# Reordering VectorE and TensorE at the join of two batches in a windowed-ratio kernel

### What does this kernel compute?

```python
def window_ratio(x):                       # x: 2 x 128 x 128 x 192, float32
    w0, w1, w2 = 1, 5, 20                  # windows over rows, columns, channels
    s = box_sum(x, 2, w1)
    num = box_sum(s * s, 3, w2)
    d = box_sum(box_sum(x * x, 2, w1), 3, w2)
    denum = d * norm[None, :, :, None]     # norm: how many columns a window holds
    return nan_to_num(num / denum, nan=1.0)

def gn(v, G=32, eps=1e-5):                 # per image and per group of 6 channels
    m, s = mean(g), var(g)                 # over rows, columns and the group's channels
    return (g - m) / sqrt(s + eps)

out = x + window_ratio(gn(x))
```

### What does the change do?

In duo 29 VectorE's late statistics are split: the mean is spread behind t1 as before, but the deviations, their squares and the sums come behind ratio 29 instead of ahead of t2 29. In duo 30 TensorE runs N 30 ahead of U 32, and the variance matmuls behind U 32 instead of ahead of N 30; S 32 runs behind D 31 instead of ahead of it. The small results of the late variance move from the columns beside N to the columns beside S, with waits that fit this place. ScalarE squares S 31 ahead of the centred input of duo 32, and takes the square roots for the scale in duo 31 instead of 30. VectorE's refinement of the root and the spread of the scale move from behind ratio 30 to behind t1 31.

```diff
@@ -141,14 +141,14 @@
 
 
         means_ps = D[:, 1, 0:6 * GROUPS].rearrange("p (g t k) -> p g t k", g=GROUPS, t=2)
-        beside = [N[:, i, PCOLS:512] for i in range(DUO)]
         mean_ps = [D[:, 1, 6 * GROUPS:7 * GROUPS], U[:, 1, PCOLS:PCOLS + GROUPS]]
         var_wide_ps = D[:, 0, 0:CHUNKS * 128].rearrange("p (j w) -> p j w", j=CHUNKS)
-        var_ps = [var_wide_ps[:, :, 0], beside[1][:, GROUPS:GROUPS + CHUNKS]]
+        beside_s = [S[:, i, PCOLS:512] for i in range(DUO)]
+        var_ps = [var_wide_ps[:, :, 0], beside_s[0][:, GROUPS:GROUPS + CHUNKS]]
 
         dev = [N[:, 0, 0:GROUPS * TRIPLES[0]].rearrange("p (g t) -> p g t", g=GROUPS),
                U[:, 0, 0:GROUPS * TRIPLES[1]].rearrange("p (g t) -> p g t", g=GROUPS)]
-        m2_sum = [D[:, 0, CHUNKS * 128:CHUNKS * 128 + GROUPS], beside[1][:, 2 * GROUPS:3 * GROUPS]]
+        m2_sum = [D[:, 0, CHUNKS * 128:CHUNKS * 128 + GROUPS], beside_s[1][:, 2 * GROUPS:3 * GROUPS]]
         offsets_wide_ps = N[:, 1, 0:CHUNKS * 128].rearrange("p (j w) -> p j w", j=CHUNKS)
         offsets_ps = offsets_wide_ps[:, :, 0:COEFS]
 
@@ -161,9 +161,9 @@
         padded, ends, heads, of_20 = (padded_0, padded_1), (end_0, end_1), (head_0, head_1), (of_20_0, of_20_1)
         rows_of = lambda line: line[:, 0:PAIR * PITCH].rearrange("p (r c) -> p r c", r=PAIR)[:, :, 0:C]
         squares_ps = U[:, 1, 0:PADDED]
-        group_var_ps = beside[1][:, 3 * GROUPS:4 * GROUPS]
-
-        root_ps, newton_ps = S[:, 1, PCOLS:PCOLS + GROUPS], S[:, 1, PCOLS + GROUPS:PCOLS + 2 * GROUPS]
+        group_var_ps = beside_s[0][:, 0:GROUPS]
+
+        root_ps, newton_ps = beside_s[1][:, 0:GROUPS], beside_s[1][:, GROUPS:2 * GROUPS]
 
         first_loaded = sem("first_loaded")
         loaded0 = [sem(f"loaded0_{j}") for j in range(LOADS)]
@@ -184,12 +184,14 @@
         offsets_in_psum = sem("offsets_in_psum")
         ssq_ready = sem("ssq_ready")
         var_in_psum = sem("var_in_psum")
+        late_var_in_psum = sem("late_var_in_psum")
         mean_ready = sem("mean_ready")
         dev_used = sem("dev_used")
         b20_ready = sem("b20_ready")
         inv_ready = sem("inv_ready")
         group_var_ready = sem("group_var_ready")
         root_ready = sem("root_ready")
+        root_refined = sem("root_refined")
         scale_ready = sem("scale_ready")
         scaled_ready = sem("scaled_ready")
         squares_ready = sem("squares_ready")
@@ -651,17 +653,21 @@
                 else:
                     take_root(n)
                     square_root(n)
+                if n == VAR_AT + 1:
+                    square_box(n - 1 + BOX_AHEAD)
+                    act.wait_ge(group_var_ready, 1)
+                    nc.scalar.activation(root_ps, dev_sum[:, :], ACT.Abs_reciprocal_sqrt)
+                    nc.scalar.activation(mean_sum[:, :], dev_sum[:, :], ACT.Abs_reciprocal_sqrt).then_inc(root_ready, 1)
                 if n + BOX_AHEAD < TOTAL:
                     keep_u(n + BOX_AHEAD)
+                if n == MEAN_AT:
+                    square_box(n + BOX_AHEAD)
                 if n + SQUARE_AHEAD < TOTAL:
                     square_xc(n + SQUARE_AHEAD)
                 if summed(n + SQUARE_AHEAD):
                     square_line(n + SQUARE_AHEAD)
-                square_box(n + BOX_AHEAD)
-                if n == VAR_AT:
-                    act.wait_ge(group_var_ready, 1)
-                    nc.scalar.activation(root_ps, dev_sum[:, :], ACT.Abs_reciprocal_sqrt)
-                    nc.scalar.activation(mean_sum[:, :], dev_sum[:, :], ACT.Abs_reciprocal_sqrt).then_inc(root_ready, 1)
+                if n not in (MEAN_AT, VAR_AT):
+                    square_box(n + BOX_AHEAD)
 
             store_last_pair(act, 1, last_stored)
 
@@ -708,8 +714,10 @@
                     pe.wait_ge(t1_ready, SWAPPED)
                 else:
                     pe.wait_ge(s2_ready, n)
+                if n == VAR_AT + BOX_AHEAD:
+                    pe.wait_ge(group_var_ready, 1)
                 if n == VAR_AT + BOX_AHEAD + 1:
-                    pe.wait_ge(scale_ready, 1)
+                    pe.wait_ge(root_refined, 1)
                 box5(S, xc_of(n), b5).then_inc(s_ready, 1)
 
             def box_u(n):
@@ -752,8 +760,6 @@
                     pe.wait_ge(ratio_ready, n)
                 else:
                     pe.wait_ge(edges_ready, 2)
-                if n == VAR_AT:
-                    average_squares(1)
                 box20(n_bank(n), s2_of(n), batch(n), DUO, tail_n_ready if in_tail(n) else None).then_inc(n_ready, 1)
 
             def average_block(j):
@@ -811,6 +817,14 @@
                 if n == 0 or n == DUOS:
                     pe.wait_ge(b20_ready, batch(n) + 1)
                 sum_d(n)
+                if n == VAR_AT:
+                    sum_n(n)
+                    box_u(n + BOX_AHEAD)
+                    pe.wait_ge(s2_ready, n + BOX_AHEAD)
+                    average_squares(1).then_inc(late_var_in_psum, 1)
+                    continue
+                if n == VAR_AT + 1:
+                    box_s(n + BOX_AHEAD - 1)
                 if n + BOX_AHEAD < TOTAL:
                     box_u(n + BOX_AHEAD)
                 sum_n(n)
@@ -864,10 +878,14 @@
                 dve.wait_ge(late_mean_in_psum, 1)
                 dve.wait_ge(xc_ready, DUOS)
                 spread_mean(1)
+
+            def deviate_late():
+
                 deviate(1, late_dev[:, :, :])
                 link(deviate(1, dev[1]))
                 squares = nc.vector.tensor_tensor(late_dev[:, :, :], late_dev[:, :, :], dev[1], ALU.mult)
                 squares.then_inc(dev_used, 1)
+                dve.wait_ge(s2_ready, MEAN_AT + BOX_AHEAD + 1)
                 sum_m2(1)
                 dve.wait_ge(dev_used, 1)
                 sum_squares(1, late_dev[:, :, :])
@@ -892,12 +910,13 @@
 
             def scale_late_bands():
 
+                dve.wait_ge(late_var_in_psum, 1)
                 link(fold_variance(1))
+                fold_group_variance()
                 for j in range(CHUNKS):
                     cols = slice(SPAN_AT[j], SPAN_AT[j + 1])
                     ins = nc.vector.tensor_scalar(b20[:, cols], b20[:, cols], inv_var[:, j:j + 1], None, ALU.mult)
                 ins.then_inc(b20_ready, 1)
-                fold_group_variance()
 
             def fold_group_variance():
 
@@ -911,7 +930,9 @@
                 link(nc.vector.tensor_tensor(newton_ps, root_ps, dev_sum[:, :], ALU.mult))
                 link(nc.vector.tensor_tensor(newton_ps, newton_ps, root, ALU.mult))
                 link(nc.vector.tensor_scalar(newton_ps, newton_ps, -0.5, 1.5, ALU.mult, ALU.add))
-                link(nc.vector.tensor_tensor(root, newton_ps, root, ALU.mult))
+                ins = nc.vector.tensor_tensor(root, newton_ps, root, ALU.mult)
+                ins.then_inc(root_refined, 1)
+                dve.wait_ge(root_refined, 1)
                 dve.wait_ge(stored[0], 16 * (HALF // 2 + 1))
                 for r in range(PAIR):
                     ins = nc.vector.tensor_copy(scale_c[:, r * C:(r + 1) * C].rearrange("p (g c) -> p g c", g=GROUPS),
@@ -1045,6 +1066,7 @@
             dve.wait_ge(raw_kept, RAW_DUOS)
             mend_edges(STEP_DUOS, RAW_DUOS - STEP_DUOS)
 
+            behind_t1 = {MEAN_AT: spread_late, VAR_AT + 1: spread_scale}
             unmeasured = [(j, g) for j in range(len(LATE_SETS)) for g in range(GROUPS)]
             for n in range(TOTAL - TAIL):
                 if n == JOIN_AT:
@@ -1063,10 +1085,10 @@
                     more = n < SWAPPED and n % SET_MORE == 0
                     arrived = arrived[:(SET_DUO if n < SWAPPED else SET_LATE_DUO)[j] + more]
                     unmeasured = unmeasured[len(arrived):]
-                quotient(n, arrived, behind_t1=spread_late if n == MEAN_AT else None,
+                quotient(n, arrived, behind_t1=behind_t1.get(n),
                          before_ratio=scale_late_bands if n == VAR_AT else None)
-                if n == VAR_AT:
-                    spread_scale()
+                if n == MEAN_AT:
+                    deviate_late()
             for n in range(TOTAL - TAIL, TOTAL):
                 quotient_by_pairs(n)
```

### What does the profiler show before the change?

One profiled execution on the slowest core, in us unless ns is written; L12 is line 12 of the kernel. 1 busy time (PEld: TensorE's weight loads), 2 busy tenths in 40 slices (PEclk: granted clock), 3 DMA queues, 4 the chain that ended last, 5 costly groups with the idle time before them and its releaser, 6 DMA issues.

```text
span 361.6 us, 7728 instructions
## 1 busy us (share of the span) xinstructions
PE 345.0 (95%) x2810; PEld 334.4 (92%) x2810; DVE 316.7 (88%) x663; ACT 271.3 (75%) x407; POOL 267.7 (74%) x217
## 2 busy tenths in 40 slices
PE   3999989999999999999999999999999999999991
PEld 3999979999999999999998999999999999999981
DVE  1999985666899999899997999999999999999984
ACT  1555548989899999889956777777877777778761
POOL 5000036787888888888757899999999999999833
PEclk9999999999999999999999999999999999999998
DMA  7999500389989986222222054777777676777779
GB/s 239 327 328 327 176 2 0 92 235 282 276 280 276 282 267 202 87 89 89 87 89 84 5 133 87 176 174 176 169 165 165 162 166 153 156 154 159 166 173 273
DMA packets 70837, 62.63 MB, mean 173 GB/s; under 512 B 1424, under 2 KB 66960, under 8 KB 70800
## 3 DMA queue, kind: packets, MB, share of 16 engines
q1 hardware_dynamic: 66208, 50.14, 44.8%
q0 software_dynamic: 4320, 11.80, 18.4%
q10 hardware_dynamic: 272, 0.20, 0.2%
HBM read 25.17 MB, written 25.17 MB: 139 GB/s over the span
## 4 chain that ended last, share of the span: by engine, by line
PE 76%; ACT 5%; DVE 2%; issue 1%; POOL 1%; POOLq 0%; DVEq 0%; ACTq 0%
PE N L687 24%; PE U L678 16%; PE S L678 13%; PE D L687 12%; PE D L743 5%; PE S L687 5%; ACT xs L592 2%; ACT xc L556 1%; ACT q L610 1%; ACT u L573 1%; POOL xs L464 1%; POOLq L102 0%; ACT b_r L644 0%; DVE xs L992 0%; DVE ratio L981 0%
## 5 line engine op out<-in xcount | busy, mean ns | idle before, releaser
L678 PE MATMUL S<-b,xs 128*128 128x128 f32 x564 | 72.0, 278 | 5.8 <-DMA xs<-x 5.8
L472 POOL TENSOR_TENSOR xs<-xs,ratio 128x768 f32<-128x768 f32 x32 | 58.4, 1824 | 25.8 <-DVE ratio L981 25.8
L678 PEld LDWEIGHTS S<-b,xs 128*128 128x128 f32 x564 | 68.2, 194 | 5.9 <-issue 5.8
L456 POOL TENSOR_TENSOR xs<-xs,mean_c 128x768 f32<-128x768 f32 x31 | 64.6, 2085 | 0.0
L973 DVE SCALAR_TENSOR_TENSOR N<-N,q 128x768 f32<-128x768 f32 x62 | 59.4, 958 | 2.9 <-PE N L687 2.3
L456 POOL TENSOR_TENSOR xc<-xs,mean_c 128x768 f32<-128x768 f32 x31 | 56.8, 1832 | 2.2 <-PE U L678 2.2
L610 ACT ACTIVATE q<-D 128x768 f32<-128x768 f32 x48 | 38.9, 810 | 24.1 <-PE D L743 13.7
L616 ACT ACTIVATE q<-q 128x768 f32<-128x768 f32 x62 | 52.3, 844 | 2.0
L687 PE MATMUL N<-b_r,xs 128*128 128x138 f32 (+2 forms) x384 | 52.4, 285 | 0.2 <-DVE ratio L981 0.2
L687 PE MATMUL N<-b,xs 128*128 128x138 f32 x372 | 50.0, 283 | 0.0
L687 PEld LDWEIGHTS N<-b_r,xs 128*128 128x128 f32 x384 | 48.4, 190 | 1.0 <-issue 0.4
(11 more groups left out here) (118 smaller groups left out, 657.6 us busy)
## 6 DMA issues: line engine op xcount, KB each, us to landing
out<-xs SPq DMA_DIRECT2D x31, 768.0 KB, 5.0
xs<-x SPq DMA_DIRECT2D x18, 768.0 KB, 5.4
xs<-xs POOLq DMA_DIRECT2D x30, 384.0 KB, 4.1
xs<-x SPq DMA_DIRECT2D x7, 1536.0 KB, 15.1
out<-xs SPq DMA_DIRECT2D x1, 384.0 KB, 5.2
out<-xs ACTq DMA_DIRECT2D x1, 192.0 KB, 4.6
out<-xs SPq DMA_DIRECT2D x1, 192.0 KB, 4.2
```

The lines of the kernel that those rows point to most:

```text
L456: nc.gpsimd.tensor_tensor(pairs(xc_of(n)), pairs(x_flat(n)), mean, ALU.subtract)\
L472: nc.gpsimd.tensor_tensor(x_flat(n), x_flat(n), ratio_of(n), ALU.add)\
L678: mm = nc.tensor.matmul(bank[:, i, chunk], rows[:, at:at + 128], weights[:, :], start=True, stop=True)
```

### What were the times without the change?

| | before |
|---|---|
| median of 3 runs | 364.08 us (363.99 to 364.29) |
| span of the profiled execution | 361.6 us |
| busy TensorE matmul (PE) | 345.0 us, 95% |
| busy TensorE weight load (PEld) | 334.4 us, 92% |
| busy VectorE (DVE) | 316.7 us, 88% |
| busy ScalarE (ACT) | 271.3 us, 75% |
| busy GpSimd (POOL) | 267.7 us, 74% |
| share of PE in the chain that ended last | 76% |

### Did it help?

The edit hardly moved the run time (-0.37%).

The changed kernel takes 362.85 us (median of 5 runs, 362.79 to 362.96), against 363.99 us for the kernel before beside it (363.93 to 364.29). The ratio is 0.9963, with a 95% interval of 0.9952 to 0.9974: faster by 0.37%, a gain between 0.9 and 1.7 us (the two medians lie 1.14 us apart). The span of the profiled execution went from 361.6 to 360.4 us.

What follows compares the result with a forecast made beforehand. The prediction took TensorE to bound the kernel at the join, standing still twice there. Its terms, 0.39 + 0.57 + 0.1 - 0.1, gave a gain of about 0.95 us: 363.15 us, range 362.8 to 363.8.

Steps and rivals of the forecast that it cites:

- VectorE's order: VectorE at the join: with t2 and ratio 29 right behind the mean copies, ratio 29 ends at 191.22 us, not 193.48.
- TensorE's order: TensorE at the join: N 30 runs at once behind D 30 and fills the time in which U 32's squares arrive.
- 0.39 and 0.57 us: TensorE's two waits, U 32 for ScalarE's second square (0.39) and N 30 for ratio 29 (0.57), both forecast to go.
- Those matmuls are only moved: The variance matmuls, placed behind U 32, find their input there; no gain or loss was counted for them.
- the sum of about 0.95 us: Forecast gain on TensorE at the join: 0.39 + 0.57 + 0.1 - 0.1 us, expected to reach the end.
- Half of S 33's 0.2 us: S 33, held by the scale's spread, took 1.54 us, some 0.2 too long; half of that was counted as gained.
- The loss of N 30 right behind ratio 29: N 30 behind D 30 on TensorE: runs at once or loses about 0.1 us, since ratio 29 ends just then.
- The waits for the group variance and for the root: S 32's group variance forecast a few tenths of a microsecond ahead of D 31's end; S 33's refined root about as close.

### Why the direction was right and the size too small

The cause of the gain is that TensorE, which bounds the kernel, no longer stands still at the join. From the end of D 30 to the end of S 33 it needed 11.98 us before and 10.81 after, and from there it runs without a gap to the last duos in both, so the span fell by the same 1.2 us (361.6 to 360.4).

- **VectorE's order was read rightly.** The prediction put the end of ratio 29 at 191.22 us, just as D 30 ends; it ended at 191.12. With the deviations put back ahead of it, in the otherwise changed kernel, the time was 367.31 us, worse than before the change (ratio 1.0093): TensorE stood still for 2.92 us, and a fall of its granted clock to 0.50 behind that cost another 1.48. N 30 right behind D 30 is only worth having with the early ratio.
- **TensorE's order was read rightly.** The prediction let N 30 fill the time in which U 32's operands arrive, and counted 0.39 and 0.57 us as gone; both went. With U 32 put back ahead of N 30 alone, U 32 waited 1.03 us for VectorE to be done with its tile, and the time was 363.83 us (ratio 0.9993). Each of the two exchanges needs the other. What ScalarE's new order and the new place of the sums contribute was not separated by a run.
- **"Those matmuls are only moved" was the step that failed.** The prediction gave the variance matmuls the same cost in their new place, and it read the idle 0.57 us as a wait of N 30, when it lies ahead of these matmuls, which then ran first behind it. Those by channel cost 0.80 us before and 0.56 after, 0.24 us that the sum of about 0.95 us left out. They were dear because they were the first behind a standstill, and not by their place: with the deviations left out of the kernel before, so that nothing made them wait, they took 0.56 us in the old place.
- **Half of S 33's 0.2 us was counted, and all of it came:** 1.54 to 1.34 us. With S 33 of the kernel before waiting for the refined root instead of the spread behind it, it also took 1.34. The prediction's half, for a wait that it held for close, was 0.10 us too little: the root is refined 0.55 us ahead of S 33's turn.
- **The loss of N 30 right behind ratio 29 was put at 0.1 us, a guess that no row gave, and was about 0.2:** 1.67 us against 1.45. With one mean copy left out, ratio 29 came 0.42 us ahead of its turn instead of 0.16, and N 30 took 1.45. The remaining 0.07 us, a product right behind the small variance matmuls, only passed from N 30 (1.52 us before) to D 31.

So the sum was 0.39 + 0.57 + 0.24 + 0.20 - 0.22 = 1.18 us instead of 0.95. That the two lie no further apart is in part luck: 0.34 us too little in two terms met 0.12 too much in a third. The measured median of 362.85 us stands at the very edge of the range of 362.8 to 363.8, and the paired ratio, 0.9963 of 364.08, gives 362.7, below it: the range had no room for a gain of more than 1.3 us. The traced 1.18 us alone would give 362.9; the ratio's interval, 0.9 to 1.7 us, takes it in, and no run explains the rest of the ratio's 1.35 us. The waits for the group variance and for the root, which the prediction held for close, left 0.44 and 0.55 us. S 32's place behind D 31 is not free to choose: with S 32 put back ahead of D 31 the time was 367.05 us, since S 32 then waits 1.23 us for the group variance, and S 33 another 0.94 for the root that hangs on D 31, and since TensorE's granted clock fell to 0.53 behind the first of these waits.

On the restart, the Trainium skill's page "TensorE: Matmul & The Clock Gate" (the section "Step-by-step: what each phase is for") says that a stream of matmuls overlaps one matmul's drain with the next one's fill, and that the queue can pull weight loads ahead of running matmuls. The traces agree in kind: the piece behind a standstill, or behind a release that came only just in time, was longer by 0.20 us (S 33), 0.22 (N 30) and 0.24 (variance matmuls, and U 32 in the kernel with U 32 ahead of N 30), and N 30, whose first weight load started 0.04 us ahead of D 30's end, took 1.67 us, but 1.45 where it started 0.28 us ahead.

### What carries over to other kernels?

Where one in-order engine bounds the kernel, a wait can cost more than its idle time, as the piece behind it restarts: compare that piece with its own kind where nothing waits (here 1.67 with 1.45, 0.80 with 0.56) before calling it "only moved". An operand that arrives just as the engine is free can still be late: here 0.16 us of lead was too little and 0.42 enough. Exchange two products in such a queue only together with the work of the other engine that releases them: each exchange that was put back alone in the finished kernel lost nearly the whole gain (363.83 us) or more (367.05 and 367.31).

### What did the runs show of the hardware that was not expected?

TensorE's clock fell behind a short standstill. With VectorE's order put back, TensorE stood still for 2.92 us and its granted clock was 0.50 behind it, so that N 30 took 3.15 us instead of 1.67. With S 32 ahead of D 31 the standstill was only 1.23 us, and the clock was 0.53 from 196.4 to 200.0 us in the profiled execution; one of the four runs of that kernel, at 365.37 us with a mean clock of 0.995, seems to have escaped it, and the other three, at 0.989 to 0.991, lay at 367.0 to 367.3. With U 32 ahead of N 30 the standstill was 1.03 us and the clock stayed at 1.00. That standstill followed D 30 directly, and the one of 1.23 us followed 0.82 us of the small variance matmuls, so that these runs do not show whether its length alone made the difference. The same new wait cost 1.7 us more in the run at 367.05 us than in the one at 365.37. The Trainium skill names these two levels in "TensorE: Matmul & The Clock Gate" ("Part 1: The HAM clock gate"), 2.4 GHz while busy and 1.2 GHz behind idleness, and the granted clocks of 1.00 and 0.50 agree.
